# Two transformer layers on one core: per-head scores on 32 rows of the array, and constant matmuls placed before waits

### What does this kernel compute?

```python
def _L0_attn_ref(...):       # autocorrelation attention: FFT of q and k, 22 lags by top_k, weighted rolls of v
    ...
def _L0_ffn_ref(...):        # top-1 of 8 experts
    ...
def _L1_attn_ref(x, slope_rate, qkvu_w, qkvu_b, out_w, out_b, theta):
    ...
    qkvu = x @ qkvu_w.T + qkvu_b
    q, k, v, u = jnp.split(qkvu, 4, axis=-1)
    ...
    q = jax.nn.silu(q)
    k = jax.nn.silu(k)
    q = _lrpe(q, theta, n)
    k = _lrpe(k, theta, n)
    tril = jnp.tril(jnp.ones((n, n), dtype=x.dtype))
    mask = jnp.exp(slope_rate * tril)
    energy = jnp.einsum('bhne,bhme->bhnm', q, k) * mask[None]
    out = jnp.einsum('bhnm,bhmd->bhnd', energy, v)
    out = out.transpose(0, 2, 1, 3).reshape(b, n, hd)
    out = _srmsnorm(out)
    out = u * out
    out = out @ out_w.T + out_b
    return out
def _L1_ffn_ref(...):        # shared expert + 3 of 15 experts by softmax
    ...
x = L0_attn_hidden_states    # 1 x 2048 x 128, float32
...
h = _layernorm(x, axis=-1) * (1 + ca) + sa
x = x + ga * _L0_attn_ref(h, ...)
h = _layernorm(x, axis=-1) * (1 + cb) + sb
x = x + gb * _L0_ffn_ref(h, ...)
...
h = _layernorm(x, axis=-1) * (1 + ca) + sa
x = x + ga * _L1_attn_ref(h, ...)
h = _layernorm(x, axis=-1) * (1 + cb) + sb
x = x + gb * _L1_ffn_ref(h, ...)
return x
```

### Which lines change?

The spread tile `qd`, its copies on ScalarE and GpSimd, and their semaphores are gone. `scores(m)` now issues eight matmuls, each with the 32 rows of one head in k and q, 128 columns wide, in two halves n = 2m and 2m+1 of four heads; a half writes a pair of banks, and three pairs rotate. `mask` multiplies a half at a time (two banks, 512 columns in all). The squares are put in the banks of the outputs, and the products with the output weights take their halves in another order. Apart from that, `keep_busy(n, bank)` is new: it multiplies the constant DFT table by 256 columns of itself, n times, into a bank that nobody reads. It is called at 12 places ahead of waits or between groups of transposes; at the start of the layer 0 expert blocks it first waits for a memset that GpSimd does after the 12th of 16 scatters.

```diff
@@ -246,6 +246,7 @@
         slot = sb("slot", [P, J], I32)
+        near = sb("near", [1, 1])
         past = sb("past", [P, E0])
@@ -273,6 +274,8 @@
+        SC_BANK = (0, 2, 6)
+
         def wait_if(eng, s, value):
@@ -310,7 +313,6 @@
         space_q = sb("space_q", [P, T])
-        qd = space_q[:, :].rearrange("p (u g h n) -> p u g h n", u=2, g=2, h=4)
         sc = space_d[:, :].rearrange("p (u g h n) -> p u g h n", u=2, g=2, h=4)
...
@@ -690,29 +692,20 @@
-            eng.wait_ge(qz_ok, 1)
-            eng.wait_ge(qkV_ok, 12)
-            eng.wait_ge(qkP_ok, 4)
             def row_of(b):
...
                 eng.wait_ge(ssr_up, b + 1)
-                eng.activation(ssr[0:1, 512 * b:512 * b + 512], ps[0:1, 6 + b % 2, :], ACT.Copy).then_inc(ssr_ok, 1)
+                eng.activation(ssr[0:1, 512 * b:512 * b + 512], ps[0:1, 4 + b % 2, :], ACT.Copy).then_inc(ssr_ok, 1)
             for m in range(J + 2):
-                if m < J:
-                    if m >= 2:
-                        eng.wait_ge(sc_up, m - 1)
-                    for h in range(2):
-                        r = eng.activation(qd[32 * h:32 * h + 32, m % 2, :, h, :], qk[32 * h:32 * h + 32, 0, :, m * P:m * P + P], ACT.Copy)
-                    r.then_inc(qdA_ok, 1)
                 if m % 4 == 1 and m > 4:
...
                     eng.activation(oT2[:, 512 * b:512 * b + 512], ps[:, 4 + b % 2, :], ACT.Square).then_inc(oT2_ok, 1)
-                if m % 4 == 0 and m >= 8:
-                    row_of(m // 4 - 2)
+                if m % 4 == 2 and m > 4:
+                    row_of(m // 4 - 1)
             row_of(3)
@@ -771,6 +764,8 @@
                                        in_=by_token(z_id[:, :])[:, j, :], in_offset=None).then_inc(scattered, 16)
+                if j == 11:
+                    eng.memset(near[:, :], 0.0).then_inc(near_ok, 1)
@@ -787,8 +782,6 @@
             seq(eng.tensor_tensor(ob_g[:, :], ob_b[:, :], gate[:, 1, 0, :], ALU.mult))
-            eng.wait_ge(angV_ok, 2)
-            eng.memset(qd[:, :, :, :, :], 0.0).then_inc(qz_ok, 1)
             eng.wait_ge(decay_ok, 1)
@@ -802,18 +795,6 @@
-            def spread_q(m):
-
-                if m >= 2:
-                    eng.wait_ge(sc_up, m - 1)
-                for h in range(2, 4):
-                    eng.tensor_copy(qd[32 * h:32 * h + 32, m % 2, :, h, :], qk[32 * h:32 * h + 32, 0, :, m * P:m * P + P]).then_inc(qdP_ok, 1)
-                    eng.wait_ge(qdP_ok, 2 * m + h - 1)
-
-            eng.wait_ge(vz_ok, 1)
-            for m in range(J):
-                spread_q(m)
-
             z_ready(eng, 3, 3)
@@ -830,6 +811,11 @@
         def _(eng):
+            def keep_busy(n, bank):
+
+                for _ in range(n):
+                    eng.matmul(ps[:, bank, 0:2 * P], dft, tab[:, 0:2 * P], start=True, stop=True)
+
             eng.wait_ge(ld_tab, 16)
@@ -905,13 +891,16 @@
             eng.transpose(ps[:, 5, 0:C], wrow[:, 4, :], ident).then_inc(wT_up, 1)
+            keep_busy(4, 7)
             eng.wait_ge(candd_ok, 1)
             eng.matmul(ps[:, 3, 0:J * 24], ones[0:J, :], cand_d[:, :, :].rearrange("a b c -> a (b c)"), start=True, stop=True).then_inc(call_up, 1)
+            keep_busy(9, 7)
...
             eng.matmul(ps[:, 0, 0:1], before, eq_run[:, J - 1:J], start=False, stop=True).then_inc(cnt_up, 1)
+            keep_busy(2, 7)
             eng.wait_ge(g_ok, 1)
@@ -924,6 +913,7 @@
             mm.then_inc(toep_up, 1)
+            keep_busy(6, 7)
@@ -941,6 +931,7 @@
                 eng.matmul(ps[:, 4 + b, :], idft, oh[:, 4 * b:4 * b + 4, :], start=True, stop=True).then_inc(attn_up, 1)
+            keep_busy(7, 3)
@@ -954,12 +945,14 @@
                     normalised(2, b)
+                    keep_busy(2, 3 if b < 3 else 7)
                 if b >= 1:
...
             mm.then_inc(score_up, 1)
+            keep_busy(4, 7)
@@ -1001,6 +994,8 @@
             eng.wait_ge(b1all_ok, 1)
+            eng.wait_ge(near_ok, 1)
+            keep_busy(14, 5)
             turn(*block_of(0, -3, 0))
@@ -1022,8 +1017,11 @@
             eng.wait_ge(y_ok, NB0)
+            eng.wait_ge(x_ok, 5)
+            keep_busy(6, 7)
             for b in range(4):
                 normalised(3, b)
+                keep_busy(2 if b < 3 else 4, 7)
             eng.wait_ge(hT_ok, 12)
@@ -1083,28 +1081,28 @@
             def scores(m):
-                eng.wait_ge(qdA_ok, m + 1)
-                eng.wait_ge(qdP_ok, 2 * m + 2)
-                if m >= 2:
-                    eng.wait_ge(sc_ok, 2 * m - 2)
-                for g in range(2):
-                    mm = eng.matmul(ps[:, 2 * (m % 2) + g, :], qk[:, 1, g, m * P:m * P + P], qd[:, m % 2, g, :, :].rearrange("p h n -> p (h n)"),
-                                    start=True, stop=True)
-                mm.then_inc(sc_up, 1)
+                for n in (2 * m, 2 * m + 1):
+                    if n >= 3:
+                        eng.wait_ge(sc_ok, n - 2)
+                    for g in range(2):
+                        for h in range(2):
+                            rows_of = slice(64 * (n % 2) + 32 * h, 64 * (n % 2) + 32 * h + 32)
+                            mm = eng.matmul(ps[:, SC_BANK[n % 3] + h, P * g:P * g + P], qk[rows_of, 1, g, m * P:m * P + P],
+                                            qk[rows_of, 0, g, m * P:m * P + P], start=True, stop=True)
+                    mm.then_inc(sc_up, 1)
...
                 if m >= 8 and m % 4 == 0:
-                    eng.wait_ge(oT2_ok, m // 4 - 1)
+                    eng.wait_ge(ssr_ok, m // 4 - 1)
                 o = ps[:, 4 + m // 4 % 2, (m % 4) * P:(m % 4 + 1) * P]
...
                                skip_group_check=True)
-                for g in range(2):
-                    eng.wait_ge(sc_ok, 2 * m + g + 1)
-                    for h in range(4):
-                        q = 2 * g + h // 2
+                for half, g, h in ((h // 2, g, h) for h2 in (0, 2) for g in range(2) for h in (h2, h2 + 1)):
+                        eng.wait_ge(sc_ok, 2 * m + half + 1)
+                        q = 2 * g + half
                         if h % 2 == 0:
@@ -1116,20 +1114,20 @@
                 eng.wait_ge(oT2_ok, b + 1)
-                if b >= 2:
-                    eng.wait_ge(ssr_ok, b - 1)
-                eng.matmul(ps[0:1, 6 + b % 2, :], ones[:, 0:1], oT2[:, 512 * b:512 * b + 512], start=True, stop=True).then_inc(ssr_up, 1)
+                eng.matmul(ps[0:1, 4 + b % 2, :], ones[:, 0:1], oT2[:, 512 * b:512 * b + 512], start=True, stop=True).then_inc(ssr_up, 1)
             eng.wait_ge(ktV_ok, 4)
             eng.wait_ge(ktA_ok, 4)
+            eng.wait_ge(qkV_ok, 12)
+            eng.wait_ge(qkP_ok, 4)
             for m in range(J + 1):
+                if m == 1:
+                    eng.wait_ge(run_ok, J)
                 if m < J:
                     scores(m)
-                if m == 1:
-                    eng.wait_ge(run_ok, J)
                 if m >= 1:
                     outputs(m - 1)
-                if m % 4 == 3 and m > 4:
+                if m % 4 == 2 and m > 4:
                     squares(m // 4 - 1)
@@ -1140,6 +1138,8 @@
                     mm.then_inc(attn_up, 1)
+            eng.wait_ge(ssr_ok, 4)
+            keep_busy(6, 7)
@@ -1474,12 +1475,15 @@
             def mask(m):
-                eng.wait_ge(sc_up, m + 1)
                 if m >= 2:
                     eng.wait_ge(o_up, m - 1)
-                for g in range(2):
-                    eng.tensor_tensor(sc[:, m % 2, g, :, :], ps[:, 2 * (m % 2) + g, :].rearrange("p (h n) -> p h n", h=4),
-                                      cmask[:, 4 * g:4 * g + 4, :], ALU.mult).then_inc(sc_ok, 1)
+                for n in (2 * m, 2 * m + 1):
+                    heads = slice(2 * (n % 2), 2 * (n % 2) + 2)
+                    bank = SC_BANK[n % 3]
+                    eng.wait_ge(sc_up, n + 1)
+                    eng.tensor_tensor(sc[:, m % 2, :, heads, :].rearrange("p g h n -> p h g n"),
+                                      ps[:, bank:bank + 2, 0:2 * P].rearrange("p h (g n) -> p h g n", g=2),
+                                      cmask.rearrange("p (g h) n -> p h g n", g=2)[:, heads], ALU.mult).then_inc(sc_ok, 1)
             eng.wait_ge(cmask_ok, 1)
             for m in range(J + 3):

```

More of the change, by code:

```diff
@@ L387, in build @@
         (ld_moe, pad_ok, pool_zero, score_up, choice_ok, count_up, slot_ok, bexp_ok, bexp_up,
-         bhotT_ok, b1all_ok, zfill, id_ok, scattered, xT_up, xT_ok, b1_ok, h_up, hA_ok, hV_ok, y_up,
+         bhotT_ok, b1all_ok, near_ok, zfill, id_ok, scattered, xT_up, xT_ok, b1_ok, h_up, hA_ok, hV_ok, y_up,
          y_ok, ld_w1_0, ld_w1_1, ld_w1_2, ld_w1_3, ld_w2_0, ld_w2_1, ld_w2_2, ld_w2_3, ld_xb_0, ld_xb_1, ld_xb_2, ld_xb_3,
@@ L391, in build @@
          ld_moe pad_ok pool_zero score_up choice_ok count_up slot_ok bexp_ok bexp_up bhotT_ok
-         b1all_ok zfill id_ok scattered xT_up xT_ok b1_ok h_up hA_ok hV_ok y_up y_ok
+         b1all_ok near_ok zfill id_ok scattered xT_up xT_ok b1_ok h_up hA_ok hV_ok y_up y_ok
```

(4 more changed lines are left out.)

### Where does the old version spend its time?

How to read it: one execution, slowest core, us unless ns; L and a number is a source line. 1 busy time by engine, 2 the same in 40 slices (tenths; PEclk the granted TensorE clock), 3 DMA queues, 4 the chain that set the end, 5 groups by cost and what they waited for, 6 DMA issues and landing times.

```text
span 428.5 us, 7326 instructions
## 1 busy us (share of the span) xinstructions
PE 335.9 (78%) x2205; PEld 278.0 (65%) x2205; DVE 277.4 (65%) x912; ACT 158.8 (37%) x316; POOL 100.8 (24%) x140
## 2 busy tenths in 40 slices
PE   1997369483006999923999999985989999999995
PEld 1966268272006999912589444344968999999995
DVE  4645566835903666659767944459883678778767
ACT  3526433360011222234773234332550543453450
POOL 7050000003871555570160322340000000000000
PEclk9999559855555999985799999997578999999999
DMA  7950000001613999731000000000000000000002
GB/s 265 264 58 1 0 2 0 0 2 36 203 49 79 276 290 317 242 110 31 2 0 2 2 0 2 2 1 25 2 1 2 25 27 12 24 24 13 24 0 99
DMA packets 33875, 26.93 MB, mean 63 GB/s; under 512 B 3603, under 2 KB 29121, under 8 KB 33721
## 3 DMA queue, kind: packets, MB, share of 16 engines
q1 hardware_dynamic: 28852, 21.61, 17.9%
q10 hardware_dynamic: 3748, 2.44, 2.1%
q0 software_dynamic: 1248, 2.57, 1.7%
HBM read 21.47 MB, written 5.13 MB: 62 GB/s over the span
## 4 chain that ended last, share of the span: by engine, by line
PE 71%; DVE 13%; POOL 6%; DMA 4%; issue 3%; ACT 2%; ACTq 0%; DVEq 0%; POOLq 0%; SPq 0%
PE ps L1175 11%; PE ps L1166 10%; PE ps L1091 7%; POOL xsort L772 5%; PE ps L990 5%; PE ps L1000 4%; PE ps L1033 3%; DVE stats L1230 2%; DVE x L1571 2%; PE ps L866 2%; PE ps L937 2%; PE ps L949 2%; PE ps L1080 2%; DMA wmod<-L_wmod 2%; PE ps L931 2%
## 5 line engine op out<-in xcount | busy, mean ns | idle before, releaser
L1571 DVE SCALAR_TENSOR_TENSOR x<-ps,cw,x 128x128 f32<-128x128 f32 x240 | 63.4, 343 | 16.5 <-PE ps L1175 16.5
L732 ACT ACTIVATE space_b<-ps,ebs 128x512 f32<-128x512 f32 x64 | 42.9, 688 | 61.0 <-PE ps L1166 60.8
L1175 PEld LDWEIGHTS ps<-ew2g,space_b 128*128 128x128 f32 x480 | 55.7, 192 | 1.1
L1175 PE MATMUL ps<-ew2g,space_b 128*128 128x128 f32 x480 | 55.8, 275 | 0.0
L1166 PE MATMUL ps<-space_r 128*128 128x512 f32 x192 | 50.4, 415 | 0.0
L1166 PEld LDWEIGHTS ps<-space_r 128*128 128x128 f32 x192 | 36.9, 199 | 7.6
L772 POOL DMA_INDIRECT xsort<-z_id,slot x16 | 21.9, 1368 | 77.8 <-DVE slot L1353 73.3
L826 POOL TENSOR_TENSOR ew2g<-ew,gate 128x128 f32<-128x128 f32 x16 | 7.3, 457 | 124.4 <-PE ps L1175 76.3
L949 PE MATMUL ps<-tab,z_id 128*128 128x128 f32 x48 | 12.6, 415 | 26.1 <-ACT z_id L578 21.1
L1481 DVE TENSOR_TENSOR space_d<-ps,wmod 128x512 f32<-128x512 f32 x32 | 20.5, 685 | 18.5 <-PE ps L1091 18.5
L645 ACT ACTIVATE space_d<-ps,b1b 128x128 f32<-128x128 f32 x46 | 14.4, 364 | 47.6 <-PE ps L990 47.6
(11 more groups left out here) (289 smaller groups left out, 635.2 us busy)
## 6 DMA issues: line engine op xcount, KB each, us to landing
space_c<-L_ffn_W SPq DMA_DIRECT2D x46, 256.0 KB, 4.2
ew<-L_ffn_eW SPq DMA_DIRECT2D x30, 64.0 KB, 1.8
tab<-table SPq DMA_DIRECT2D x1, 1873.5 KB, 10.2
xsort<-space_e SPq DMA_DIRECT2D x1, 1483.5 KB, 12.9
xb<-xsort ACTq DMA_DIRECT2D x23, 64.5 KB, 3.5
x<-L_attn_hidden_states SPq DMA_DIRECT2D x2, 512.0 KB, 5.0
z_id<-ytok SPq DMA_DIRECT2D x4, 256.0 KB, 4.0
out<-x SPq DMA_DIRECT2D x4, 256.0 KB, 2.3
```

What stands on the lines that cost most here:

```text
L732: eng.activation(hid[:, u, 512 * b:512 * b + 512], ps[:, b, :], ACT.Relu, bias=ebs[:, u:u + 1]).then_inc(hid_ok, 1)
L1175: mm = eng.matmul(ps[:, 4 + b, (j % 4) * P:(j % 4 + 1) * P], hid[:, u, j * P:j * P + P], ew2g[:, u, :], start=True, stop=True)
L1571: r = eng.scalar_tensor_tensor(out=x[:, j, :], in0=ps[:, 4 + b, (j % 4) * P:(j % 4 + 1) * P], scalar=w, in1=x[:, j, :], op0=ALU.mult, op1= ...
```

### How fast was the old version?

| | before |
|---|---|
| median of 3 runs, us | 429.91 (429.86 to 432.61) |
| the profiled execution, us | 430.75 |
| its span, us | 428.5 |
| PE / PEld / DVE / ACT / POOL busy, us | 335.9 / 278.0 / 277.4 / 158.8 / 100.8 |
| mean granted TensorE clock | 0.856 |
| chain that ended last: PE / DVE / POOL / DMA | 71% / 13% / 6% / 4% |
| busy in 240.9 to 283.5 us: PE / DVE / ACT / POOL, us | 42.60 / 23.96 / 14.41 / 15.71 |

### What happened to the run time?

New time over old: 0.9473, so faster.

| | before | after |
|---|---|---|
| median, us | 431.17 (429.86 to 432.61, 4 runs) | 408.42 (407.34 to 409.50, 4 runs) |
| ratio after / before, 95% interval | | 0.9473 (0.9434 to 0.9511) |
| span of the profiled execution, us | 428.5 | 407.0 |
| mean granted TensorE clock | 0.856 | 0.928 |

The time is inside the forecast range (391 to 412), 8 us above the 400 that was given as likeliest. The page after has these lines: the span, PE's busy time, and PEclk in 40 slices of 10.2 us, which answers to the earlier trace rows.

What follows compares the result with a forecast made beforehand. It took TensorE, never resting in layer 1's attention, and the lower clock elsewhere as the limits: 429.9 less 16 for scores and 15 for fillers is about 399, given as 400 us, range 391 to 412.

Steps and rivals of the forecast that it cites:

- The scores, forecast at 16 us: Layer 1's attention: scores on separate row quarters overlap, about 0.75 us, block 1.7 to 1.85 from 2.86; sixteen blocks give 16 us.
- The fillers, forecast at 15 us: Stretches where chain work runs at the lower clock: fillers give back 15 us over five places.
- Ahead of layer 0's attention output, forecast 6: Before the first output projection: 6 us back, with L931 at 6.65 us against 3.6 at full rate.
- Around the choice of experts, forecast 2: Around the expert choice: 2 us back from work that ran at the lower clock.
- At layer 0's first expert blocks, forecast 2.5: At the first expert blocks: 2.5 us back from work that ran at the lower clock.
- Ahead of layer 1's attention, forecast 1: Before layer 1's attention: 1 us back from work that ran at the lower clock.
- At the router, forecast 3.5: At the router: 3.5 us back, part of the gain taken by VectorE's softmax and fillers ahead of real transposes.
- The other side, forecast at 437 us: Row quarters do not overlap, fillers miss the clock and delay transposes 0.9 us at a dozen places; slower, chance 0.02.

### Why was the prediction right, and where its sum was too large?

**The main cause of the measured 22.8 us** is that the score products of four heads now run at the same time on four quarters of the array's rows. With the new scores alone the kernel took 415.9 us against 430.6, 14.7 us of the whole; in the traces the score stage shrinks from 50.67 to 35.41 us, and with all products put on the same 32 rows the kernel took 453.5 us. The rest, about 8 us, is the filler multiplications, constant products that nobody reads, keeping TensorE's granted clock up while it waits: alone they took the old kernel to 422.6 us, 7.9 less, and the mean granted clock from 0.856 to 0.94.

**The scores, forecast at 16 us: right in mechanism, and in size because two errors cancelled.** The forecast argued from the overlap that the output products already showed on column quarters, and put the scores of a block at 0.75 us and the block at 1.7 to 1.85. Measured were 0.67 and 1.62. With all products of a block on one quarter its 16 records take 2.12 us where they take 0.74 on four, at nearly full clock both times, so the overlap is a factor of about 3. The Trainium skill (TensorEngine Tiling (Array Packing), Key Properties) says that different tiles of the array can load weights and multiply in parallel; these runs agree. Sixteen blocks at 1.24 us less would give 19.8 us, and 15.3 came out. Of the missing 4.5 us, 4.3 are at the opening: the fourth block's scores start 7.8 us behind the state products (the work ahead of the scores) before and 8.4 behind them in the changed kernel, where three blocks at 1.24 us less should have brought them 3.7 us closer. In the chain of the changed kernel:

```profile
228.71 1.15 DVE space_c L1470
229.92 1.11 issue
231.02 0.69 DVE space_d L1484
231.76 0.71 PE ps L1090 x8
...
233.87 1.18 PE ps L1090 x16
```

VectorE has to finish two passes over the states (1.22 us each) before the first mask (L1484), at the same distance behind the state products as before. TensorE used to fill that time with the scores of two blocks (3.46 us). Now the scores of a block and a half fill the three pairs of banks after 1.17 us, and TensorE rests 2.6 us until the first mask frees a pair; the first full block behind that rest runs at a granted clock of 0.50 (1.18 us for its scores). Other profiles of these scores have two or three blocks at the lower clock there, and the stage then takes 36.7 us. The forecast had named VectorE as close behind, but had not taken off this opening; by luck its slow estimate of the block made up for it.

**The fillers, forecast at 15 us: this term was mis-sized by a factor of two.** It measured 7.9 us alone, and 6.2 us between the profiles before and after. Place by place, in those two:

- *Ahead of layer 0's attention output, forecast 6, found 4.0.* The aggregation of the lagged values went from 6.65 to 3.58 us, as forecast. But 0.3 us of the 4.0 were there ahead of the first filler, and the clock fell all the same at 51.8 us, half a microsecond into the products with the matrix of lags (64 columns wide), behind short rests of 0.2 to 0.6 us, so those kept 3.30 us of their 3.69, and the fillers behind them ran slowly and outlasted the copies they bridge by 1.3 us. With three of them in place of six the same stretch was 0.9 us shorter, but a second profile of the changed kernel with all six, in which the clock fell later, was 0.7 us shorter too.
- *Around the choice of experts, forecast 2, found 1.9.*
- *At layer 0's first expert blocks, forecast 2.5, found 0.7.* The loads of the first blocks of tokens were issued 6.0 us sooner than before, the fillers held TensorE 0.8 us beyond the landing of the first, full rate then gave the 2.5 us (the fourth block is transposed 7.7 us sooner than before), and 1.0 us went in small stalls for later loads, the first for the fifth block, whose load took 3.31 us. The last block is transposed 6.7 us sooner.
- *Ahead of layer 1's attention, forecast 1, found 1.3.*
- *At the router, forecast 3.5, found a loss of 1.7.* This is 5.2 us of the gap and the failed step. The transposes of the router's weights did start 2.2 us sooner after the attention, but the forecast counted a stretch as won once its clock was up, and did not follow the clock on to the work behind it. The first experts' products now end sooner, while the softmax on VectorE takes as long as ever; TensorE rests from 291.2 to 293.4 us, the clock falls at 294.2 us, in the transposes behind that rest, and the products with the experts' biases (16 partitions) and the 128-partition products behind them take 7.16 and 5.44 us against 4.03 and 5.13 before. With seven more fillers in this place the pair took 9.16 us again and the kernel 405.9 us. How much is lost varies: 12.60, 12.50 and 10.80 us for the pair in three profiles with the change's fillers and scores. In the one with 10.80 TensorE had rested as long and the clock fell 2.6 us into the bias products, so the rest alone does not fix when the clock falls; what does stays open.

**The other side, forecast at 437 us,** needed row quarters that do not overlap and fillers that only delay. Its own terms, 0.9 us at each of a dozen places on top of 429.9, make about 441. Neither happened; a kernel without the overlap does end on that side (453.5 us), further out than forecast.

**The chances** (0.96 for faster by over 1%) fit. The score term stood on rows that showed the same kind of overlap, and those carried most of the gain.

### What carries over to other kernels?

Here products with a short contraction were cheap only because neighbours in the queue used different row quarters (0.74 us a block against 2.12 on one quarter): look for pieces in the trace that already overlap on column quarters, and price the new ones from them. Once such products are three times shorter, price the opening of their stage anew, since another engine's preparation that used to be hidden is now bare. A filler is worth the real work that runs at the higher clock behind it, minus its own overrun; follow the granted clock through to the next rest and the next narrow work, because time won in front of a wait whose end does not move becomes a longer rest.

### What did the runs show of the hardware?

TensorE can be busy without a gap and still be at the lower clock. With the scores of all heads put on the same 32 rows, so that the 32-row products ran one after another, it was busy for all of 245.8 to 251.1 us at a granted clock of 0.50, and the clock was 0.58 on average from 228 to 306 us; the same products on four quarters ran at 1.00 from 236.5 us to the end of the stage at 263.4. In the changed kernel 7.16 us of unbroken bias products, from 16 partitions, ran at 0.50 from end to end, and the clock rose only 3.5 us into the 128-partition products behind them. With TensorE kept at work up to them, the clock fell 3.6 us into those bias products, and 3.4 us into them in the kernel before. The Trainium skill (TensorE: Matmul & The Clock Gate, Part 1: The HAM clock gate) says that the clock follows how busy the engine has been; here busy time as the profile shows it was not enough to tell the level.

When the clock falls also differed between executions of one kernel: the 16 lag-matrix records took 3.30 us in one profile of the changed kernel and 2.38 in another, a difference as large as the 0.9 us that three fillers fewer seemed to win there.
